# Routing in a fused cross-attention and mixture-of-experts block: full weight rows, moved router steps, earlier row loads

## Chip, cores and metric

One Trainium2 chip, one core. The metric is the device time of one execution in microseconds (us). The kernel is written with explicit instruction queues for each engine, semaphores between them and buffers placed by hand: TensorE (PE), VectorE (DVE), ScalarE (ACT), GpSimd (POOL), and SyncE (SP), which only issues DMAs. All data are fp32, apart from small bf16 masks and counts.

## What is computed

4 x 1024 tokens of 256 values go through gated cross-attention and then through a gated mixture of experts. Cut to what matters:

```
x = x + tanh(g_xattn) * xattn(layernorm(x), ctx)       # 8 heads of 64, 154 context rows per batch, masked
h = layernorm(x)
scores = sigmoid(h @ gate_w.T); sc = scores + e_bias   # 32 experts in 8 groups of 4
group_scores = sum of the 2 best sc of each group; keep 4 groups
topk_idx = 6 best sc in those groups; topk_w = scores[topk_idx]
topk_w = 2.5 * topk_w / (sum(topk_w) + 1e-20)
moe = sum over the 6 experts of topk_w * (relu(h @ up_e.T)^2 @ down_e.T)
shared = relu(h @ shared_up.T)^2 @ shared_down.T
out = x + tanh(g_ffn) * (moe + shared)
```

## The kernel before

The 4096 tokens are 32 tiles of 128 (index T or t); four tiles make a block b (0 to 7). There are three stages.

**Attention loop** (iterations T = 0 to 34, every engine runs its own copy of the loop). PE does, for tile T, `scores(T)`; for T-2 `probs_t` (ten transposes of the probabilities in three groups g = 0, 1, 2) and `heads_out`; for T-3 `attn_out`; for T+2 `queries`. DVE takes the maxima (`maxima`, `scale_maxima`), divides by the sums on some tiles (`normalise`), adds the residual (`residual(T-3)`: x_all, L763, and the statistics of the second norm) and inverts the sums of the exponentials (`invert`, L754). ACT takes the exponentials (`exps`, L530) and copies results out of PSUM. The queries of tile T+1 are saved by ACT at the start of its iteration, ahead of the exponentials.

Into this, one block's second norm and routing are laced, over six iterations:

- T%4 = 2: DVE `norm_out(b)` takes 1/sqrt of the variance by Newton steps and writes four `x_n` tiles (L814). Between those steps the weights of the block before (b-1) are made: a reduction over `picked` (L777), the sum, its inverse, the scaling, and the write to the rows of b-1 (L799), which raises `s_slot`.
- T%4 = 3: PE `normed_2_t(b, 0)` and `(b, 1)` transpose `x_n` into PSUM banks 5 and 4; ACT `save_x2t` (L575) copies both, after the first of its three groups of exponentials. Bank 4 is also that of `probs_t` group 1, which therefore waits for the copies; `logits` follows behind `queries`, and `logits_t` ends the iteration. DVE `router_groups` waits for it, makes scores, biased scores and the groups' sums, and stands ahead of `invert(T)`, thus also ahead of `maxima(T+1)`.
- T%4 = 0: DVE `router_select(b)` finds groups and experts (`sel`, L874).
- T%4 = 1: PE `ranks(b)` (waits for `sel`), then DVE `router_slots(b)`: the place of each token in each expert's region, and `hot` and `picked`, two instructions over 4 x 6 x 32 elements that pick the chosen scores.

**Scatter.** POOL scatters each normed tile six times, once per chosen expert, into `routed_rows` in HBM (L443): 192 scatters of 128 rows. A row is 256 values, 6 keys, 6 weights, 6 destinations, a base and a pad: ROW = 276 words. Six scatters go with each iteration from T = 11 on, tied to PE's and ACT's progress by `slot_step`; behind the loop each is followed by a small memset as a pause (L437).

**Between the stages.** PE does the shared experts of blocks 0 to 4 (`up`, `down`; four instructions of `up(i, s)` and two of `down(i, h)` per block), the routing of block 7, and small products that turn the counts into a table of 224 row tiles (`exp_i`: the expert of each, `row_i`: its first row). As soon as the counts are known (`end_i`), SP stores padding behind each expert's last row (32 DMAs, L357). Then it waits for the scatters of blocks 0 and 1, for `s_row` (the table) and for `s_up` at 20, i.e. for up(4), whose input lies where rows are loaded, and loads rows (`load_rows`, L372).

**Expert loop.** 112 pairs of row tiles. Each engine runs its own copy of the loop over p:

- SP loads the rows of pair p into a ring of six once transposes and `pick_rows` of p-6 are done. Pairs 0 to 7 need the first two blocks' scatters alone, pair 8 and on all.
- PE transposes the rows of p+2 (`rows_t`, L1381), multiplies p by the up weights (L1393) and p-2 by the down weights (L1408). The expert's number comes from a register, four loaded at a time, in every even step. One piece of the shared experts of blocks 3 to 7 is laced in, in about one step of four (L1279, L1289).
- ACT copies the transposed rows (L621), copies the up weights at a register offset (L634) and scales half of the results by the row's weight (L645). Its copy for pair 6 waits for the scatters of blocks 1, 4 and 7.
- DVE does relu and square (L1022, L1024), scales the other half (L1033), adds a token's parts (L1041 to L1046) from about pair 45 on, and in every even step `pick_rows`: from each row's 6 keys it finds which of its six choices this expert is, and takes weight and destination by a product and a reduction.

```python
                V.tensor_tensor(pick[:], r[:, :, R_W:R_W + 2 * TOPK].rearrange("p a (c k) -> p a c k", c=2),
                                is_e[:].unsqueeze(2).broadcast_to([P, 4, 2, TOPK]), ALU.mult)      # L1012
                dve.drain()
                V.tensor_reduce(pair_w[:, q % 8, :, :], pick[:], op=ALU.add, axis=AX_X)            # L1015
```

- POOL scatters the results to `token_parts` (L480); ACT loads a token tile's six parts when all are there. The last four tiles are summed behind the loop with help of PE (L1435).

## Time and profile before

| | |
|---|---|
| median of 3 runs | 779.16 us (779.0 to 780.77) |
| profiled execution | 778.78 us |
| its span | 777.0 us, 17709 instructions |
| PE busy | 706.8 us (91%) |
| DVE busy | 521.5 us (67%) |
| POOL busy | 491.0 us (63%) |
| ACT busy | 454.5 us (58%) |
| DMA | 144.72 MB, mean 186 GB/s |

The chain of work that ended last is 45% PE, 16% DVE, 11% POOL, 7% DMA, 6% ACT; in three stages: attention loop to about 355 us, what lies between to about 440, the expert loop to about 752, and the last sums. In a timeline row stand start and duration in us, engine, line, operation, result and operands, and in square brackets how long the engine was idle before it and what ended that. Rows of waits give the engine and line that waited, for whom, the total in us, how often, and the longest. Lines are those of the kernel before.

### The profile page before, as it was taken

How to read it: one execution, taken by the hardware profiler on the slowest of the kernel's cores; microseconds unless marked ns; L12 is line 12 of the kernel's file. 1: busy time of each engine (PE TensorE's matmuls, PEld its weight loads, DVE VectorE, ACT ScalarE, POOL GpSimd, SP SyncE). 2: the span in 40 equal slices, each digit the busy share in tenths (PEclk: the TensorE clock that was granted, in tenths of full speed). 3: DMA queues.
4: the chain of work that ended last, by engine and by line, in shares of the span. 5: the costliest groups of instructions: out<-in, count | busy, mean ns of one | idle time of the engine just before them, and what ended most of it. 6: DMA issues, size and time to landing. Idle time of an engine off the chain costs nothing.

```text
span 777.0 us, 17709 instructions
## 1 busy us (share of the span) xinstructions
PE 706.8 (91%) x5360; PEld 599.5 (77%) x5360; DVE 521.5 (67%) x1782; ACT 454.5 (58%) x1299; POOL 491.0 (63%) x532
## 2 busy tenths in 40 slices
PE   5978898999899999988999799999999999989977
PEld 4868787788788888766674689988898888978856
DVE  0757568686868686875573255565578888888783
ACT  0267556677777777771524445566755665556620
POOL 1244423466666666575888867777777777767772
PEclk9999999999999999999999899999999999999998
DMA  8960000134222222252829766656699999999864
GB/s 311 375 208 2 1 2 2 52 114 172 89 89 89 89 89 89 102 187 81 309 104 302 226 200 188 207 172 191 197 328 311 319 340 328 302 322 334 269 210 149
DMA packets 78237, 144.72 MB, mean 186 GB/s; under 512 B 13750, under 2 KB 60097, under 8 KB 77120
## 3 DMA queue, kind: packets, MB, share of 16 engines
q1 hardware_dynamic: 51472, 67.46, 27.9%
q0 software_dynamic: 19968, 52.34, 18.3%
q10 hardware_dynamic: 6704, 23.80, 9.4%
q8 instruction: 44, 0.72, 0.4%
q14 instruction: 49, 0.40, 0.2%
HBM read 78.00 MB, written 69.73 MB: 190 GB/s over the span
## 4 chain that ended last, share of the span: by engine, by line
PE 45%; DVE 16%; POOL 11%; DMA 7%; issue 6%; DVEq 6%; ACT 6%; ACTq 1%; SPq 0%; POOLq 0%
PE ps L1408 8%; PE ps L1393 8%; POOL routed_rows L443 7%; PE ps L1195 5%; PE ps L1381 4%; PE ps L1289 4%; DMA mid<-routed_rows 3%; PE ps L1092 3%; PE ps L1205 3%; ACT att L530 3%; POOL bias_o L437 3%; PE ps L1146 2%; PE ps L1182 2%; DMA picked<-in_mask 2%; DVE nmax L745 2%
## 5 line engine op out<-in xcount | busy, mean ns | idle before, releaser
L443 POOL DMA_INDIRECT routed_rows<-x_n,slots x120 | 121.2, 1010 | 69.0 <-issue 23.6
L480 POOL DMA_INDIRECT token_parts<-hid,place x112 | 114.0, 1018 | 43.5 <-issue 27.6
L621 ACT ACTIVATE att<-ps 128x512 f32<-128x512 f32 x106 | 63.3, 597 | 107.5 <-PE ps L1381 101.6
L1408 PE MATMUL ps<-big,att 128*128 x448 | 118.5, 387 | 8.3 <-DVE picked L1033 2.7
L1393 PEld LDWEIGHTS ps<-att 128*128 128x128 f32 x848 | 111.3, 192 | 5.5
L1393 PE MATMUL ps<-att 128*128 128x128 f32 x848 | 111.7, 275 | 0.0
L1408 PEld LDWEIGHTS ps<-big,att 128*128 128x128 f32 x448 | 78.4, 190 | 28.5 <-issue 21.8
L530 ACT ACTIVATE att<-ps,nmax,rstd 128x154 f32<-128x154 f32 x176 | 81.9, 495 | 19.9 <-DVE nmax L750 19.8
L1195 PE MATMUL ps<-att,big 128*64 128x128 f32 x1024 | 70.7, 282 | 18.8 <-DVE x_all L763 13.8
L634 ACT ACTIVATE att<-big 128x256 f32 x224 | 80.2, 408 | 2.4 <-issue 1.8
L1195 PEld LDWEIGHTS ps<-att,big 128*64 128x64 f32 x1024 | 59.9, 139 | 26.8 <-DVE x_all L763 16.0
L1381 PE MATMUL ps<-cst,mid 128*128 128x128 f32 x448 | 69.0, 277 | 10.5 <-DMA mid<-routed_rows 10.5
L547 ACT ACTIVATE att<-ps 128x512 f32<-128x512 f32 (+1 forms) x96 | 48.6, 558 | 32.8 <-PE ps L1182 32.7
L443 POOL DMA_INDIRECT routed_rows<-big,slots x48 | 49.5, 1032 | 26.9 <-issue 9.4
L745 DVE TENSOR_REDUCE nmax<-ps 128x3 f32<-128x462 f32 (+1 forms) x96 | 52.0, 569 | 20.8 <-PE ps L1146 20.8
L1022 DVE TENSOR_SCALAR hot<-ps 128x256 f32<-128x256 f32 x56 | 23.8, 424 | 61.7 <-PE ps L1381 60.4
L1381 PEld LDWEIGHTS ps<-cst,mid 128*128 128x128 f32 x448 | 53.4, 144 | 12.5 <-DMA mid<-routed_rows 6.9
L1092 PE MATMUL ps<-big,hid 128*128 128x128 f32 x512 | 62.9, 276 | 0.0
L1205 PE MATMUL ps<-hid,big 128*128 128x256 f32 x256 | 61.7, 384 | 0.0
L1092 PEld LDWEIGHTS ps<-big,hid 128*128 128x128 f32 x512 | 60.0, 193 | 0.5 <-issue 0.5
L1205 PEld LDWEIGHTS ps<-hid,big 128*128 128x128 f32 x256 | 46.2, 190 | 6.0 <-issue 0.5
L426 POOL TENSOR_TENSOR att<-att,rsum 128x1232 f32<-128x1232 f32 x7 | 15.7, 2246 | 45.7 <-DVE rsum L754 45.7
(254 smaller groups left out, 1463.7 us busy)
## 6 DMA issues: line engine op xcount, KB each, us to landing
mid<-routed_rows SPq DMA_DIRECT2D x224, 138.0 KB
big<-token_parts ACTq DMA_DIRECT2D x19, 768.0 KB
x_n<-token_parts ACTq DMA_DIRECT2D x9, 768.0 KB, 6.2
routed_rows<-pad_row SPq DMA_DIRECT2D x1, 4416.0 KB, 23.9
routed_rows<-pad_row SPq DMA_DIRECT2D x32, 138.0 KB, 2.8
x_all<-in_x SPq DMA_DIRECT2D x4, 1024.0 KB, 13.0
big<-in_x_t SPq DMA_DIRECT2D x4, 1024.0 KB, 15.0
big<-in_w_moe SPq DMA_DIRECT2D x2, 2048.0 KB, 9.1
```

Of the source, the lines that this page charges most:

```text
L443: nc.gpsimd.indirect_dma_start(rows, bass.IndirectOffsetOnAxis(ap=slots[:, t, k:k + 1], axis=0), normed(t), None).then_inc(s_sca[t // TB % ...
L480: nc.gpsimd.indirect_dma_start(parts, bass.IndirectOffsetOnAxis(ap=place[:, p // 2 % 8, p % 2 * 2 + j:p % 2 * 2 + j + 1], axis=0), y_sb[p ...
L530: ins = A.activation(prob[T % 3][:, h * JP:h * JP + J], ps[:, q, i * J:(i + 1) * J], ACT.Exp, bias=nmax[:, T % 2, h:h + 1], scale=rstd1[:, ...
L621: A.activation(xt(p), ps[:, p % 2, :], ACT.Copy).then_inc(s_xts, 1)
L634: ins = A.activation(w_up[p % 2][:, j, :], w_exp[:, bass.ds(e, 1), 0:256].rearrange("p a n -> p (a n)"), ACT.Copy)
L745: V.tensor_reduce(nmax[:, T % 2, h:h + n], ps[:, q, 0:n * J].rearrange("p (a j) -> p a j", a=n), op=ALU.max, axis=AX_X, negate=True)
L1092: ins = M(ps[:, 6, m * P:(m + 1) * P], wq[:, c, m * P:(m + 1) * P], xt_in[:, T, c, :], start=c == 0, stop=c == KC - 1, skip_group_check=True)
L1195: ins = M(ps[h % 2 * DH:(h % 2 + 1) * DH, 7, h // 2 * P:(h // 2 + 1) * P], v_all[b][:, at:at + DH], prob_t[:, c * P:(c + 1) * P], start=c ...
L1205: ins = M(ps[:, 7, 0:D], att_t[:, m * P:(m + 1) * P], wo[:, m, :], start=m == 0, stop=m == MC - 1, skip_group_check=True)
L1381: ins = nc.tensor.transpose(ps[:, p % 2, j * 256 + c * P:j * 256 + (c + 1) * P], ring[:, p % 6, j, c * P:(c + 1) * P], ident)
L1393: ins = M(ps[:, 2 + p % 2, j * P:(j + 1) * P], w_up[p % 2][:, j, c * P:(c + 1) * P], xt(p)[:, j * 256 + c * P:j * 256 + (c + 1) * P], star ...
L1408: ins = M(ps[:, 6 + p % 2, j * D:(j + 1) * D], h_t[:, p % 2, j * P:(j + 1) * P], w_exp[:, bass.ds(e, 1), 256:512].rearrange("p a n -> p (a ...
```

## The change

- A row carries the scaled weights of all 32 experts in place of the 6 chosen ones: ROW goes from 276 to 302 words. `router_slots` makes them (scores times `sel`, sum, inverse, scaling of 4 x 32 elements) and raises `s_slot` itself, at T%4 = 1; `hot`, `picked` and the weights' steps in `norm_out` go. What shared the memory of `hot` and `picked` now lies in two scratch tensors; offsets in `att` move by 104.
- `pick_rows` takes only the destination by product and reduction; the weight is copied from the row at a register offset, the expert's number, for which DVE loads four registers per call.
- `router_groups` is split: `router_scores` stands behind `invert(T)` at T%4 = 3, `router_groups` behind the maxima at T%4 = 0.
- `normed_2_t(b, 1)` uses bank 6, the queries' one (bank 4 for block 7). `probs_t` group 1 no longer waits for the copies; `queries` does, at T%4 = 1, i.e. in the same iteration, and the transposes wait for the queries saved before.
- POOL starts its scatters one iteration sooner, so 48 instead of 54 are left behind the loop.
- Behind the loop PE does block 7's transposes, logits and ranks ahead of parts of down(0), which can be issued in two halves; down(1, 1), down(2, 0) and down(2, 1) come later. DVE's order follows.
- SP starts to load rows after up(3) and waits for up(4) only at pair 3.

The diff, without the sizes and offsets that follow from it and without the parts of `router_slots` where the same steps are laced among the old ones:

```diff
-R_ID, R_W, R_TO, R_BASE, ROW = D, D + TOPK, D + 2 * TOPK, D + 3 * TOPK, D + 3 * TOPK + 2
+R_ID, R_W, R_TO, R_BASE, ROW = D, D + TOPK, D + TOPK + NE, D + 2 * TOPK + NE, D + 2 * TOPK + NE + 2
...
+        def x2t_bank(b, j):
+            return 5 if j == 0 else 6 if b < NBLK - 1 else 4
...
-            sp.wait_ge(s_up, 4 * 5)
+            sp.wait_ge(s_up, 4 * 4)
...
             for p in range(N_PAIRS):
+                if p == 2048 // (2 * ROW):
+                    sp.wait_ge(s_up, 4 * 5)
...
-            for T in range(11):
+            for T in range(10):
...
-            for T in range(11, NT + 2):
+            for T in range(10, NT + 2):
                 for k in range(TOPK):
                     slot_step(T, k)
-                    scatter((T - 11) * TOPK + k)
+                    scatter((T - 10) * TOPK + k)
...
-                V.scalar_tensor_tensor(y, a, 1.5, y, ALU.add, ALU.mult)
-                if b >= 1:
-                    V.tensor_tensor(r[:, :, R_W:R_W + TOPK], w, total[:].unsqueeze(2).broadcast_to([P, TB, TOPK]),
-                                    ALU.mult).then_inc(s_slot, 1)
...
+                newton(mv[:, :, 1], y, a, half, tmp)
...
-            def router_groups(b):
+            def router_scores(b):
                 dve.wait_ge(s_lt, b + 1)
...
+            def router_groups():
...
             def router_slots(b):
+                r = normed_blk(b)
+                w = r[:, :, R_W:R_W + NE]
+                dve.drain()
+                V.tensor_tensor(w, score[:], sel[:], ALU.mult)
+                V.tensor_scalar(r[:, :, R_TO:R_TO + TOPK], cst[:, C_DST:C_DST + TB * TOPK].rearrange("p (t k) -> p t k", t=TB),
+                                float(TB * b * P * TOPK), None, ALU.add)
+                dve.drain()
+                V.tensor_reduce(total[:], w, op=ALU.add, axis=AX_X)
                 dve.wait_ge(s_rk, b + 1)
...
-                V.tensor_tensor(hot[:], key[:].unsqueeze(2).broadcast_to([P, TB, TOPK, NE]),
-                                best[:, :, 0:TOPK].unsqueeze(3).broadcast_to([P, TB, TOPK, NE]), ALU.is_equal)
-                V.tensor_tensor(picked[:], hot[:], score[:].unsqueeze(2).broadcast_to([P, TB, TOPK, NE]), ALU.mult)
...
+                V.tensor_tensor(w, w, total[:].unsqueeze(2).broadcast_to([P, TB, NE]), ALU.mult).then_inc(s_slot, 1)
...
+                if T % 4 == 0 and T >= 8:
+                    router_groups()
...
-                if T % 4 == 3 and T >= 7:
-                    router_groups((T - 7) // 4)
                 if T % 4 == 0 and T >= 8:
                     router_select((T - 8) // 4)
                 if T < NT:
                     invert(T)
+                if T % 4 == 3 and T >= 7:
+                    router_scores((T - 7) // 4)
+            router_scores(7)
+            router_groups()
+            router_select(7)
             add_shared(0, 0)
+            router_slots(7)
             add_shared(0, 1)
-            router_groups(7)
-            router_select(7)
             add_shared(1, 0)
-            router_slots(7)
-            router_weights(7)
-            add_shared(1, 1)
 
             dve.wait_ge(s_cnt, 1)
...
+            add_shared(1, 1)
...
+                dve.load(regs[q % 2], exp_i[0:1, 4 * q:4 * q + 4])
...
-                V.tensor_tensor(pick[:], r[:, :, R_W:R_W + 2 * TOPK].rearrange("p a (c k) -> p a c k", c=2),
-                                is_e[:].unsqueeze(2).broadcast_to([P, 4, 2, TOPK]), ALU.mult)
-                dve.drain()
-                V.tensor_reduce(pair_w[:, q % 8, :, :], pick[:], op=ALU.add, axis=AX_X)
-                dve.drain()
-                V.tensor_tensor(place[:, q % 8, :], pair_w[:, q % 8, :, 1], to_spill[:], ALU.add).then_inc(s_pick, 1)
+                V.tensor_tensor(pick[:], r[:, :, R_TO:R_TO + TOPK], is_e[:], ALU.mult)
+                for j in range(4):
+                    e = dve.snap(regs[q % 2][j], min_val=0, max_val=NE - 1)
+                    V.tensor_copy(pair_w[:, q % 8, j:j + 1], r[:, j, R_W:R_W + NE][:, bass.ds(e, 1)])
+                dve.drain()
+                V.tensor_reduce(picked_to[:], pick[:], op=ALU.add, axis=AX_X)
+                dve.drain()
+                V.tensor_tensor(place[:, q % 8, :], picked_to[:], to_spill[:], ALU.add).then_inc(s_pick, 1)
...
+                if T >= 9 and T % TB == 1:
+                    pe.wait_ge(s_x2t, 2 * ((T - 9) // TB) + 2)
...
-                elif g == 1:
-                    if T >= 5:
-                        pe.wait_ge(s_x2t, 2 * ((T - 1) // TB))
-                else:
+                elif g == 2:
...
-                    pe.wait_ge(s_pt, 3 * min(TB * b + 5, NT))
+                if j == 1 and b < NBLK - 1:
+                    pe.wait_ge(s_q, min(TB * b + 9, NT))
+                elif j == 1:
+                    pe.wait_ge(s_pt, 3 * NT)
...
-            def down(i, h):
-                if h == 0:
-                    pe.wait_ge(s_h, 4 * i + 4)
-                if i == 0:
-                    pe.wait_ge((s_q, s_x1)[h], NT)
-                else:
-                    pe.wait_ge(s_acc, 2 * i - 1 + h)
-                for t in (2 * h, 2 * h + 1):
+            def down(i, h, tiles=(0, 1)):
+                if 0 in tiles:
+                    if h == 0:
+                        pe.wait_ge(s_h, 4 * i + 4)
+                    if i == 0:
+                        pe.wait_ge((s_q, s_x1)[h], NT)
+                    else:
+                        pe.wait_ge(s_acc, 2 * i - 1 + h)
+                for t in [2 * h + a for a in tiles]:
                     for s in range(4):
                         ins = M(ps[:, 6 + h, t % 2 * D:(t % 2 + 1) * D], h_shared[i][:, s, t * P:(t + 1) * P], down_sh[:, s, :],
                                 start=s == 0, stop=s == 3, skip_group_check=True)
-                ins.then_inc(s_dn, 1)
+                if 1 in tiles:
+                    ins.then_inc(s_dn, 1)
...
-            down(0, 0)
             normed_2_t(7, 0)
             normed_2_t(7, 1)
-            down(0, 1)
+            down(0, 0, (0,))
             logits(7)
             up(2, 0)
             logits_t(7)
+            down(0, 0, (1,))
             up(2, 1)
             up(2, 2)
             up(2, 3)
+            down(0, 1, (0,))
+            ranks(7)
+            down(0, 1, (1,))
             down(1, 0)
-            ranks(7)
-            down(1, 1)
-            down(2, 0)
             pe.wait_ge(s_slot, NBLK)
...
-            down(2, 1)
+            down(1, 1)
             pe.wait_ge(s_til, 1)
...
-            for s in range(4):
-                up(4, s)
+            down(2, 0)
+            up(4, 0)
+            up(4, 1)
+            down(2, 1)
+            up(4, 2)
+            up(4, 3)
             pe.wait_ge(s_row, 1)
```

## Rows read from the trace of the kernel before

**Rows 1.** busy time by stretch: us, then each engine, clock, DMA share

```profile
200.00:300.00 100.00, 94.08 (x965) 82.13 (x965) 77.07 (x313) 80.29 (x269) 63.41 (x64) 1.00 0.25 90
420.00:440.00 20.00, 13.78 (x53) 9.13 (x53) 1.81 (x8) 10.61 (x21) 17.85 (x28) 0.83 0.89 270
600.00:700.00 100.00, 95.05 (x612) 83.11 (x611) 82.81 (x239) 59.90 (x147) 71.99 (x71) 1.00 0.96 323
```

**Rows 2.** PE's waits, 100 to 345: total us, times, longest

```profile
PE ps L1195 <- DVE x_all L763: 7.3, 6, 1.3
PE ps L1182 <- ACT mid L575: 5.2, 5, 1.0
PE ps L1240 <- DVE sel L874: 1.9, 5, 0.6
```

**Rows 3.** timeline of POOL: start, us, engine, line, op, tiles, idle before

```profile
367.50 0.96 POOL L443 DMA_INDIRECT routed_rows<-big,slots  x1 [0.30 <-issue]
...
369.01 0.97 POOL L443 DMA_INDIRECT routed_rows<-big,slots  x1 [0.17 <-issue]
```

**Rows 4.** timeline of ACT

```profile
451.03 0.60 ACT L621 ACTIVATE att<-ps 128x512 f32<-128x512 f32 x1 [4.46 <-DMA routed_rows<-att,slots]
```

**Rows 5.** timeline of PE after the loop

```profile
431.64 1.09 PE L1381 MATMUL ps<-cst,mid 128*128 128x128 f32 x4 [4.79 <-DMA mid<-routed_rows]
...
453.45 1.13 PE L1408 MATMUL ps<-big,att 128*128 x4 [1.71 <-ACT hid L645]
```

**Rows 6.** timeline of SP's queue

```profile
406.04 21.04 SPq L357 DMA_DIRECT2D routed_rows<-pad_row  x32
428.01 7.12 SPq L372 DMA_DIRECT2D mid<-routed_rows  x12
```

**Rows 7.** the expert products, L1408: min/median/max ns, first and last start

```profile
L1408 PE MATMUL ps<-big,att x448: 379/379/478, 440.8 to 751.4; 128*128 x150
```

**Rows 8.** PE's waits, 600 to 700

```profile
PE ps L1381 <- DMA mid<-routed_rows: 4.3, 4, 2.1
```

**Rows 9.** DVE's waits, 600 to 700

```profile
DVE hot L1022 <- PE ps L1381: 5.1, 7, 1.6
DVE x_n L1022 <- PE ps L1381: 2.9, 5, 1.0
```

**Rows 10.** timeline of DVE, norm_out of one block

```profile
254.81 0.94 DVE L777 TENSOR_REDUCE weight<-picked 128x24 f32<-128x768 f32 x1
...
257.62 0.16 DVE L803 TENSOR_TENSOR nwt<-rstd 128x4 f32<-128x4 f32 x1
257.86 0.16 DVE L805 TENSOR_TENSOR nwt<-nwt 128x4 f32<-128x4 f32 x1
...
259.13 1.38 DVE L814 TENSOR_SCALAR x_n<-x_all,mv,rstd 128x256 f32<-128x256 f32 x4
```

**Rows 11.** timeline of ACT in the same block

```profile
261.46 0.48 ACT L530 ACTIVATE big<-ps,nmax,rstd 128x154 f32<-128x154 f32 x1 [0.80 <-DVE nmax L750]
...
262.85 1.08 ACT L575 ACTIVATE mid<-ps 128x512 f32<-128x512 f32 x2
```

**Rows 12.** timeline of DVE, from the scores to the residual

```profile
269.41 0.29 DVE L831 TENSOR_SCALAR score<-ps 128x128 f32<-128x128 f32 x1 [4.11 <-PE ps L1233]
...
276.34 0.41 DVE L763 TENSOR_TENSOR x_all<-ps,x_all 128x256 f32<-128x256 f32 x1
```

**Rows 13.** DVE's waits, 140 to 345

```profile
DVE nmax L745 <- PE ps L1146: 2.7, 5, 0.7
```

**Rows 14.** timeline of PE, the counts of the tile table

```profile
404.58 0.41 PE L1344 MATMUL ps<-ones_bf,run 128*128 128x2 bf16 x6 [0.78 <-DVE att L924]
```

**Rows 15.** the page, DMA queues: packets, MB, share of 16 engines

```profile
q1 hardware_dynamic: 51472, 67.46, 27.9%
```

**Rows 16.** timeline of DVE, the product in pick_rows

```profile
651.34 0.21 DVE L1012 TENSOR_TENSOR pick<-mid,is_e 128x48 f32<-128x48 f32 x1
```

**Rows 17.** timeline of PE's weight loads, an even pair

```profile
562.01 0.73 PEld L1408 LDWEIGHTS ps<-big,att 128*128 128x128 f32 x4 [0.28 <-issue]
```

92 lines of the change are left out of this document (23 added, 69 removed).

## Prediction

> **What bounds the kernel now.** The busy times by stretch come first: TensorE (PE) is 94% busy in the attention loop and 95% in the expert loop, only 69% between them [rows 1], so time goes where PE waits, and between the two stages. In the loop PE waits 7.3 us for the residual `x_all` of VectorE (DVE), 5.2 us for ACT's copy of the transposed second norm (`mid`, L575) and 1.9 us for DVE's `sel` [rows 2]: about once each per block of four tiles, in one chain that runs through DVE. After the loop two chains run side by side. GpSimd (POOL) scatters what is left of the 192 row groups, 1.51 us each once the pauses start (367.50 to 369.01) [rows 3]; ACT waits 4.46 us for the last to land, until 451.03 [rows 4]. PE does the shared experts and the routing of block 7, then waits 4.79 us for the first pair's rows (431.64) and later 1.71 us at the expert product of pair 4 [rows 5]. The row loads begin only at 428.01, behind SP's 32 padding stores (406.04 to 427.08) and up(4) [rows 6]. The expert loop then takes 310.6 us for 448 products, four a pair: 2.77 us a pair [rows 7]. It is balanced: in 600 to 700 PE waits just 4.3 us, all for row loads [rows 8], DVE waits 8.0 us [rows 9], DMA is 96% busy [rows 1], and POOL adds its issue time to 72%.
>
> **Attention loop.** Five terms.
> - The weights leave norm_out. Their 0.94 us reduction and the steps laced in run from 254.81 to 257.62; of this the norm's own five steps need 1.2 us at 0.24 us (257.62 to 257.86) and some 0.2 us for the first instructions, so the four `x_n` instructions start at 257.7 instead of 259.13: -1.4 us [rows 10]. The next maxima follow, and behind them ACT's exponentials, which at 261.46 had waited 0.80 us for them; ACT was busy until 260.66, so 0.8 of the 1.4 us arrives. The copies L575 (262.85 to 263.93) move with it and end at 263.1 [rows 11].
> - The transposes move to bank 6. PE's 1.0 us wait for these copies [rows 2] ended at 263.93, with six probability transposes (0.9 us) still to do before the queries. Now those are done during the wait, and the queries start with the copies' end, 263.1 instead of 264.85: -1.75 us for both terms. What the new waits hold up: behind the one for s_q in normed_2_t stand attn_out and all that follows, but ACT copies the queries before it starts the exponentials, so it has ended by 260.66; behind the one at the queries stand logits and heads_out, counted here.
> - Groups behind the maxima. Scores are waited for at 269.41 and the residual that PE needs starts at 276.34, 6.93 us of pure DVE work [rows 12]. The order of that work changes, its sum doesn't: only the reciprocal of `invert` leaves it, -0.15 us. The maxima come 1.4 us sooner, but the next step of PE needs the residual, which hides it; without that cover (the first block, where PE also waited for ACT's exponentials) it is worth 1.3 us.
> - The two 768-element instructions leave router_slots. DVE waits 0.5 us per block for PE right behind them (2.7 us in 5 cases) [rows 13], so nothing is gained there. The new product, reduction and scaling of 128 elements are shorter and stand in the same place.
> - The first scatter comes one iteration sooner. POOL's six fit an iteration as before: nothing by itself.
>
> First block (copies 0.7, maxima 1.3, reciprocal 0.1): -2.1. Five blocks at 1.9: -9.5. Last block, where ACT holds PE and the DVE terms show as 1.2 and 0.2: -1.4. **Sum -13.0 us**. The three waits of rows 2 alone are 14.4. Bounds: -6 if the chains of ACT and DVE put half of it elsewhere, -15 if all goes.
>
> **Between the stages.** Block 7's norm goes ahead of down(0), so its routing ends some 6.5 us sooner, and PE's 0.78 us wait for the weights at 404.58 goes [rows 14]. Two new ones come, by estimate 0.45 us (logits behind ACT's copies) and 1.2 us (tile table, with one product less ahead of it): the shared work ends 0.7 us later. But the counts are ready near 399 instead of 405, SP's 21.04 us of stores end near 420.6 [rows 6], and three pairs load while PE works. Their rows are there when PE asks: the first transposes at 428.3 instead of 431.64, and what came behind them, a second wait for rows and slow steps at a granted clock of 0.83 in 420 to 440, between the levels of 1.2 and 2.4 GHz, after PE's idle time [rows 1, 5], goes too: I put the first expert product at 435.0 instead of 440.8 [rows 7], -5.8 us. Six scatters fewer are left, 48 for 54: 6 x 1.51 = 9.1 us [rows 3], so the last lands at 441.9 (loop gain apart). Pair 6's copy on ACT is due 5.8 us sooner, at 440.8, and waits 1.1 us for it. Before, 4.46 us on ACT cost PE 1.71, so 1.1 costs nothing: -1.7 us [rows 4, 5]. **Sum -7.5 us**; bounds -4 (the loads still late by one wait) and -9.
>
> **Expert loop.** Two costs.
> - Rows grow from 276 to 302 words. Row loads are most of what queue q1 moves here: 67.46 MB in 27.9% of the span, 311 MB per ms [rows 15]. 224 x 128 x 104 B = 3.0 MB more is 9.6 us of all 16 engines; half of the pairs load while DMA is over 90% busy. I take **+4**, bounds 0 (the rest hides it) and +9.6. The scatters' 2.6 MB lie beside POOL's own issue time: nothing, or 1 us in the tail without that cover.
> - pick_rows gets a load of four registers and four copies at register offsets; its product and reduction halve from 48 to 24 elements (0.21 us for the product [rows 16]), about -0.05. No DVE row has a register offset. From below: small instructions with no drain between them start 0.07 us apart, 4 x 0.07 = 0.28. From above: four at a drained step of 0.24 [rows 10] plus the 0.28 us that PE's sequencer loses at such a load [rows 17] = 1.24. I take 0.55 per two pairs, nearer the lower end, since the load falls behind a running instruction of 0.42 us. DVE's waits are 8.0 us in 100, 0.44 us per two pairs [rows 9], so 0.1 us x 34 double pairs (562, where the token sums start, to 751) = **+3** (0 to 27). Before 562 DVE waits longer: nothing. At the very end, where DVE is behind, +0.7. The later pick also delays SP's next row load, inside the 4.
>
> By the Trainium skill (DMA: Bandwidth & Descriptors, "Latency and other measured facts") a `tensor_load` takes at least about 600 ns; PE shows 0.28 us of one. By that rule some 0.2 us more would be bare on DVE per two pairs, and this term would be near +10.
>
> **Sum** against the profiled execution, 778.78 us (0.4 below the median of the runs, 779.16): -13.0 - 7.5 + 4 + 3 + 0.7 = -12.8, **766 us**, and the same for the median.
>
> **Rivals.**
> - *The expert loop pays nothing.* Loads and copies sit in waits: 778.8 - 20.5 = 758 us. For it: PE is the busiest engine. Against it: 0.44 us of slack and 4.3 us of waits for rows already.
> - *The loop gain is half.* ACT, which works without a break from the maxima of one block to the next norm, or the new wait ahead of the queries takes over: -6.5 instead of -13, 773 us.
> - *The expert loop gives much back.* DMA's full 9.6 instead of 4: 771 us; with 0.3 us too much per double pair (10 instead of 3) on top, 778.6, no change.
> - *Slower: register copies make DVE the bound.* Place: pick_rows in pairs 45 to 111. Above 0.44 us per double pair each further 0.1 us costs 3.4 us; the gains of 20.5 less 4.7 are gone at 0.44 + 15.8 / 34 = 0.90 us. At the upper price of 1.24 the loss is 27 us: 785 us. For it: DVE is nearly as full as PE there. Against it: PE pays 0.28 us for the same load, and its products at register offsets nothing visible.
> - *The change does not act as written.* A new wait could keep the old order only at the queries, which is the second rival.
>
> **Chances and range.** About 0.3% (2.3 us) is what a measurement of this kernel can tell from no change. Forecast 0.45 (762 to 770); nothing paid 0.23; half the loop 0.13; much given back (771) 0.10; no change (778.6) 0.03; slower 0.06. So faster by over 0.3% 0.90 (rounded down from the first four), same 0.04, slower 0.06. The range leaves out the slower case, no change and the outer part of the others: 755 to 776.
>
> **What would show it.** Right: no wait of PE for L575 at the transposes, norm_out's `x_n` 1.4 us sooner behind its residual, a block of four tiles 1.9 us shorter, the first row transposes without a DMA wait, the last scatter 9 us nearer to the loop's end, ACT not held by it. Wrong, step by step: blocks as long as before with a new PE wait at the queries; a wait for the tile table over 2 us; pick_rows longer by over 0.7 us with PE waiting for DVE's output; PE waits for row loads well over 4.3 us in a hundred. The whole forecast fails if the expert loop needs over 2.90 us per pair.

## The result, and the profile after

The changed kernel takes 785.73 us, median of 14 runs (782.93 to 790.81); the kernel before took 780.65 beside it. The ratio is 1.008 (95% interval 1.0056 to 1.0104). Forecast were 766 us, a range of 755 to 776 and a chance of 0.06 for slower: wrong in sign and outside the range.

The profiled execution took 784.59 us with a span of 782.8 (before: 778.78 and 777.0). Cut at three places, its 5.8 us more come together like this:

| stretch | before | after | difference | forecast |
|---|---|---|---|---|
| to the loop's last attention product | 369.3 | 358.4 | -10.9 | -13.0 |
| from there to the first expert product | 71.5 | 74.2 | +2.7 | -5.8 |
| first to last expert product | 310.6 | 328.0 | +17.4 | +7 less the 1.7 at pair 6 |
| from there to the end | 25.6 | 22.2 | -3.4 | +0.7 |

So three of the four are wrong, two in sign and one by a factor. The busy time by stretch (us, then each engine, clock, DMA share and GB/s as in [rows 1]) shows where:

```profile
200.00:300.00 100.00, 95.95 (x1011) 85.60 (x1010) 73.67 (x288) 84.00 (x286) 61.91 (x64) 1.00 0.28 100
388.00:414.00 26.00, 25.04 (x93) 15.25 (x92) 8.33 (x22) 6.31 (x11) 23.19 (x35) 1.00 1.04 262
420.00:440.00 20.00, 15.56 (x91) 14.13 (x92) 7.16 (x29) 8.34 (x21) 9.07 (x14) 0.75 0.57 187
600.00:700.00 100.00, 89.27 (x567) 77.39 (x568) 85.79 (x284) 56.58 (x139) 68.07 (x65) 1.00 0.94 309
```

PE is busier in the attention loop (95.95 for 94.08) and less in the expert loop (89.27 for 95.05), where DVE has gone from 82.81 to 85.79. The row 388 to 414 is the stretch of the padding stores, and stands for something new: the DMA engines are full (1.04) and move only 262 GB/s. The kernel before, in the same 26 us around its stores:

```profile
406.00:432.00 26.00, 21.07 (x69) 10.76 (x68) 7.62 (x21) 9.81 (x16) 23.18 (x35) 0.98 0.89 283
```

More busy time, fewer bytes. What that does to the first rows shows in the timelines of SP's queue and of PE after the change (the answers to [rows 5, 6]; L359 padding stores, L374 row loads, L1356 row transposes, L1383 expert products):

```profile
387.92 21.38 SPq L359 DMA_DIRECT2D routed_rows<-pad_row  x32
410.07 23.03 SPq L374 DMA_DIRECT2D mid<-routed_rows  x13
```

```profile
423.74 2.10 PE L1356 MATMUL ps<-cst,mid 128*128 128x128 f32 x8 [7.88 <-DMA mid<-routed_rows]
...
432.55 1.03 PE L1383 MATMUL ps<-big,att 128*128 x4
```

The first row load is issued at 410.07 and the transposes start at 423.74, 13.7 us later; before, 428.01 and 431.64, 3.6 us. Loading sooner was meant to take away PE's wait of 4.79 us, and there is one of 7.88 us in its place.

In the expert loop the line of the products answers to [rows 7], PE's and DVE's waits in 600 to 700 to [rows 8, 9]:

```profile
L1383 PE MATMUL ps<-big,att x448: 379/379/789, 432.6 to 760.6; 128*128 x150
```

```profile
PE ps L1383 <- DVE scratch L1001: 5.7, 4, 1.6
PE ps L1383 <- DVE hid L1001: 5.5, 6, 1.4
PE ps L1356 <- DMA mid<-routed_rows: 0.6, 2, 0.3
```

```profile
DVE is_e L974 <- issue: 3.5, 16, 0.4
```

2.93 us a pair, over the 2.90 at which the prediction said that it would fail. PE no longer waits for row loads (4.3 before, 0.6 now) but 11.2 us for DVE's save of the odd pairs, and DVE's 8.0 us of waits for PE are gone. What DVE does between two pairs is in its timeline, picking and what stands around it:

```profile
687.66 0.42 DVE L992 SCALAR_TENSOR_TENSOR att<-ps,scratch 128x256 f32<-128x256 f32 x1
688.24 0.18 DVE L974 TENSOR_TENSOR is_e<-mid,tile_key 128x24 f32<-128x24 f32 x1 [0.16 <-issue]
688.34 0.16 DVE L976 TENSOR_TENSOR to_spill<-mid,x_n 128x4 f32<-128x4 f32 x1
688.57 0.18 DVE L978 TENSOR_TENSOR pick<-mid,is_e 128x24 f32<-128x24 f32 x1
688.71 0.56 DVE L981 COPY pair_w<-mid 128x1 f32 x4
689.34 0.18 DVE L983 TENSOR_REDUCE picked_to<-pick 128x4 f32<-128x24 f32 x1
689.60 0.16 DVE L985 TENSOR_TENSOR place<-picked_to,to_spill 128x4 uint32<-128x4 f32 x1
689.67 0.42 DVE L1014 TENSOR_TENSOR x_all<-x_all,big 128x256 f32<-128x256 f32 x1
```

and the same of the kernel before:

```profile
650.68 0.42 DVE L1024 SCALAR_TENSOR_TENSOR att<-ps,hot 128x256 f32<-128x256 f32 x1
651.02 0.17 DVE L1008 TENSOR_TENSOR is_e<-mid,tile_key 128x24 f32<-128x24 f32 x1
...
651.98 0.42 DVE L1046 TENSOR_TENSOR x_all<-x_all,x_n 128x256 f32<-128x256 f32 x1
```

From one 256-element instruction to the next: 2.01 us (687.66 to 689.67) where it was 1.30 (650.68 to 651.98), +0.71. Over the double pairs (two pairs, four row tiles, one `pick_rows`) from 24 on it is +0.80 in the median and +0.84 in the mean. The parts can be read off: 0.16 us of bare load in this one (0.26 in the mean, and the 0.08 by which neighbours overlap is lost), and four copies in 0.56 us. The load itself is a row of DVE's sequencer, min/median/max in ns:

```profile
L968 DVEq TENSOR_LOAD <-exp_i x56: 339/348/683, 430.3 to 753.5; - x56
```

348 ns for four registers, most of it beside the running instruction of 0.42 us. The same sequencer has a row for each register offset:

```profile
L980 DVEq FUSED_REGOPS  x224: 67/67/67, 431.4 to 755.1; - x112
```

The copies start 0.135 us apart in the median; in static4 below, whose copies have no offset, it is 0.06.

### The profile page after: what moved, and what is told of

It is laid out like the page before. It is cut to its first block, busy times and chain, and to the rows that moved or that the text cites. A ratio compares the mean times of both kernels' runs of the same rounds, so it can differ in the third digit from the quotient of the medians.

```text
span 782.8 us, 18200 instructions
## 1 busy us (share of the span) xinstructions
PE 706.3 (90%) x5360; PEld 602.6 (77%) x5360; DVE 536.0 (68%) x1990; ACT 453.1 (58%) x1299; POOL 481.1 (61%) x526
## 4 chain that ended last, share of the span: by engine, by line
PE 50%; DVE 23%; DVEq 9%; issue 7%; ACT 4%; DMA 3%; SPq 2%; ACTq 1%
PE ps L1383 7%; PE ps L1368 7%; PE ps L1162 6%; PE ps L1062 4%; PE ps L1172 4%; DVEq L1028 4%; PE ps L1356 3%; PE ps L1260 3%; PE ps L1116 3%; PE ps L1149 3%; ACT att L534 2%; PE ps L1227 2%; DVE big L1009 2%; DMA scratch<-in_mask 2%; DMA mid<-routed_rows 2%
## 5 line engine op out<-in xcount | busy, mean ns | idle before, releaser
L447 POOL DMA_INDIRECT routed_rows<-x_n,slots x120 | 116.8, 973 | 59.5 <-issue 22.5
L484 POOL DMA_INDIRECT token_parts<-hid,place x112 | 112.0, 1000 | 60.9 <-PE ps L1356 32.7
L1383 PE MATMUL ps<-big,att 128*128 x448 | 121.0, 393 | 25.1 <-DVE scratch L1001 11.7
L1383 PEld LDWEIGHTS ps<-big,att 128*128 128x128 f32 x448 | 79.0, 192 | 47.5 <-issue 40.6
L534 ACT ACTIVATE att<-ps,nmax,rstd 128x154 f32<-128x154 f32 x176 | 82.4, 505 | 11.7 <-DVE nmax L754 11.6
L1356 PE MATMUL ps<-cst,mid 128*128 128x128 f32 x448 | 69.0, 278 | 8.5 <-DMA mid<-routed_rows 8.5
L484 POOL DMA_INDIRECT token_parts<-scratch,place x56 | 58.2, 1039 | 27.6 <-PE ps L1356 13.8
L447 POOL DMA_INDIRECT routed_rows<-big,slots x48 | 47.0, 979 | 28.9 <-issue 8.5
L1356 PEld LDWEIGHTS ps<-cst,mid 128*128 128x128 f32 x448 | 53.7, 144 | 10.3 <-issue 8.7
L990 DVE TENSOR_SCALAR scratch<-ps 128x256 f32<-128x256 f32 x56 | 23.8, 424 | 43.8 <-PE ps L1356 41.6
## 6 DMA issues: line engine op xcount, KB each, us to landing
x_all<-in_x SPq DMA_DIRECT2D x4, 1024.0 KB, 12.8
big<-in_w_moe SPq DMA_DIRECT2D x2, 2048.0 KB, 10.9
```

The costliest lines, as they stand in the source:

```text
L447: nc.gpsimd.indirect_dma_start(rows, bass.IndirectOffsetOnAxis(ap=slots[:, t, k:k + 1], axis=0), normed(t), None).then_inc(s_sca[t // TB % ...
L484: nc.gpsimd.indirect_dma_start(parts, bass.IndirectOffsetOnAxis(ap=place[:, p // 2 % 8, p % 2 * 2 + j:p % 2 * 2 + j + 1], axis=0), y_sb[p ...
L534: ins = A.activation(prob[T % 3][:, h * JP:h * JP + J], ps[:, q, i * J:(i + 1) * J], ACT.Exp, bias=nmax[:, T % 2, h:h + 1], scale=rstd1[:, ...
L1356: ins = nc.tensor.transpose(ps[:, p % 2, j * 256 + c * P:j * 256 + (c + 1) * P], ring[:, p % 6, j, c * P:(c + 1) * P], ident)
L1383: ins = M(ps[:, 6 + p % 2, j * D:(j + 1) * D], h_t[:, p % 2, j * P:(j + 1) * P], w_exp[:, bass.ds(e, 1), 256:512].rearrange("p a n -> p (a ...
```

## The experiments

Each group of runs stands beside runs of the kernel before on the same chip. "Ratio" is to those, with its 95% interval. "Rows" is the time from the first row load's issue to the first row transpose (whichever PE waits for last, the rows or its own work before), "tail" the time from block 7's rank products to the first expert product, "loop" from first to last expert product; these three are of one profiled execution each.

| run | median us | ratio | rows | tail | loop |
|---|---|---|---|---|---|
| before (276 words) | 780.65 | 1 | 3.6 | 44.4 | 310.6 |
| after (302 words) | 785.73 | 1.008 (1.0056 to 1.0104) | 13.7 | 51.9 | 328.0 |
| one_copy | 772.21 | 0.9897 (0.9841 to 0.9952) | 10.6 | 48.8 | 313.2 |
| static4 | 772.11 | 0.989 (0.9838 to 0.9943) | 10.7 | 48.8 | 323.0 |
| six_words | 778.2 | 0.9985 (0.9956 to 1.0014) | 6.6 | 44.7 | 316.7 |
| before_302 | 785.94 | 1.0078 (1.0037 to 1.012) | 9.5 | 50.9 | 308.0 |
| load_twice | 782.26 | 1.0018 (0.9982 to 1.0054) | 10.5 | 48.9 | 327.2 |
| load_16 | 784.5 | 1.0047 (1.0009 to 1.0084) | 9.8 | 48.4 | 328.4 |
| act_pick | 770.21 | 0.9827 (0.9784 to 0.987) | 10.4 | 48.6 | 318.6 |
| before_304 | 782.84 | 1.0004 (0.9969 to 1.0038) | 3.5 | 44.0 | 311.1 |
| after_304 | 775.6 | 0.995 (0.9922 to 0.9978) | 6.6 | 42.8 | 328.3 |
| act_304 | 767.19 | 0.9805 (0.9758 to 0.9852) | 6.5 | 43.0 | 320.5 |
| before_300 | 778.5 (one run) | | 4.1 | 47.1 | 310.1 |
| before_298 | 788.31 (one run) | | 8.6 | 50.2 | 314.2 |
| load_hidden | 768.11 | 0.9862 (0.9817 to 0.9907) | 6.5 | 42.9 | 323.5 |
| load_static | 770.52 | 0.9869 (0.983 to 0.9907) | 6.5 | 42.9 | 320.1 |

bank_back and groups_back, read for their attention loop alone, stand in the third group.

**First group: which of the two, DVE or the rows?**

one_copy takes load and register offsets out of DVE:

```diff
-                dve.load(regs[q % 2], exp_i[0:1, 4 * q:4 * q + 4])
...
-                for j in range(4):
-                    e = dve.snap(regs[q % 2][j], min_val=0, max_val=NE - 1)
-                    V.tensor_copy(pair_w[:, q % 8, j:j + 1], r[:, j, R_W:R_W + NE][:, bass.ds(e, 1)])
+                V.tensor_copy(pair_w[:, q % 8, :], r[:, :, R_W])
```

> The changed kernel without its register load on DVE and with one copy of four fixed elements in place of the four register-indexed copies; every row takes the weight of expert 0, so the selection of the right weight is left out. Theory A (DVE's longer weight picking makes DVE the bound of the expert loop: first to last expert product grew by 17.4 us): the loop comes back to about 311 us and the time to 767 to 772, DVE waits for PE again in 600 to 700. Rival B (the 302-word rows cost it in the DMA engines): the loop stays at 325 or more, the time at 783 or more.

static4 keeps four copies, without the load. Both take the weight of expert 0 for every row, so the choice of the right weight is left out:

```diff
-                    V.tensor_copy(pair_w[:, q % 8, j:j + 1], r[:, j, R_W:R_W + NE][:, bass.ds(e, 1)])
+                    V.tensor_copy(pair_w[:, q % 8, j:j + 1], r[:, j, R_W:R_W + 1])
```

> The changed kernel without its register load on DVE, and with its four copies at fixed offsets; the selection of the right weight is left out. Theory A: the load's gap of some 0.3 us of the 0.95 us that a double pair grew by is gone, and 0.65 us is 0.2 us more than the slack of 0.44: the loop takes 315 to 321 us, the time is 773 to 779. If the four copies are the whole cost it stays within 3 us of 785.7; if the load is the whole cost it falls to 768 like the kernel with one copy. Rival B: no change from 785.7.

one_copy: 13.5 us below the changed kernel (10 below the second sample of it that follows), its loop 313.2, DVE waiting for PE again. Theory A holds, though time and loop lie 0.2 and 2 us above what it gave. static4 came out as low as one_copy (772.11, below the 773 to 779 expected), so four copies of 154 ns are not what costs; the load and the offsets are. Its profiled execution was the longest of its six (778.04), with a loop of 323.0, in which PE waited 10.4 us in 560 to 700 for row loads and hardly for DVE: a loop length of one execution carries some 5 us of such waits.

six_words is the kernel before with the order, the bank, the groups and the early loads, but six weights a row, picked as before. Beside the change its diff lacks the hunks on `ROW`, `norm_out`, `router_slots` and `pick_rows`, and this one:

```diff
-            for T in range(11, NT + 2):
+            for T in range(10, NT + 2):
                 for k in range(TOPK):
                     slot_step(T, k)
```

> The kernel before with everything of the change but its rows: six weights a row (276 words), the weights computed in the second norm as before and picked as before; groups behind the maxima, transposes in the queries' bank, the new order between the stages and the earlier first row loads are in. Theory A: the expert loop is as in the kernel before (310.6 us), the attention loop gains some 7 us of its 11, the time is 766 to 772. Theory C (the late landing of the first rows, 13.6 us after their issue, comes from the 1208-byte rows): the first row transposes run within 4 us of the first load's issue, and the time between the start of the last block's shared work and the first expert product is 3 to 5 us shorter than in the changed kernel. Rival D (it comes from loads issued into the padding stores' backlog, whatever the width): no shorter than in the changed kernel by over 1.5 us.

First the rows. They are used 6.6 us after the issue, not within 4, but PE asks for them only then: it does shared work until 425.08 and waits 0.99 us for ACT, not for the rows.

```profile
426.07 1.06 PE L1398 MATMUL ps<-cst,mid 128*128 128x128 f32 x8 [0.99 <-ACT hid L563]
```

By the semaphore of the loads the first pair was there 3.7 us after its issue, at 423.2, although the loads stand behind the padding stores as in the changed kernel. So rival D falls and theory C holds.

The time is 778.2 us, hardly better than before and far from 766 to 772. ACT's timeline shows why. Its copy of pair 6 waits for the last scatter:

```profile
446.80 0.60 ACT L626 ACTIVATE att<-ps 128x512 f32<-128x512 f32 x1 [8.17 <-DMA routed_rows<-att,slots]
```

The kernel before passed this point at 451.03 after 4.46 us [rows 4]. Everything gained by then, 8.0 us at the first expert product (432.8 for 440.8), is cut to 4.2 us (446.80 for 451.03) and to 2.2 at pair 8, because POOL started scattering in the same iteration as before and ends 4.2 us sooner, no more. In the changed kernel, which starts one iteration earlier, the last scatter starts at 428.71 and no row of ACT waits for it. "Nothing by itself", said the prediction of that step; by this trace it is what lets the rest through, though no run moves it alone.

before_302 widens the rows of the kernel before by 26 unused words, and nothing else:

```diff
-R_ID, R_W, R_TO, R_BASE, ROW = D, D + TOPK, D + 2 * TOPK, D + 3 * TOPK, D + 3 * TOPK + 2
+R_ID, R_W, R_TO, R_BASE, ROW = D, D + TOPK, D + 2 * TOPK, D + 3 * TOPK, D + 3 * TOPK + 28
```

> The kernel before with rows of 302 words in place of 276 (26 unused words behind the base flag) and nothing else of the change; two small buffers share others' place for it. Theory A with the prediction's term for the bytes: the expert loop takes 0 to 6 us more than 310.6, the time is 781 to 787. Rival B: the loop grows by 15 us or more, the time is 795 or more. Theory C: the stretch from the first padding store (406) to the first expert product grows by 2 us or more.

+5 us, inside the range for the bytes, but in another place: the expert loop has not grown (308.0), and the tail has grown from 44.4 to 50.9. Rival B falls, theory C holds. Busy time by stretch and PE's timeline of this run:

```profile
406.00:432.00 26.00, 20.10 (x66) 10.15 (x64) 6.94 (x21) 9.81 (x16) 23.18 (x35) 0.93 1.04 276
```

```profile
437.63 1.08 PE L1381 MATMUL ps<-cst,mid 128*128 128x128 f32 x4 [11.54 <-DMA mid<-routed_rows]
```

With rows 9% wider the engines are 17% longer busy (1.04 for 0.89) and move fewer bytes per us than before. Bytes alone don't do that.

**Second group: the load, the copies, and the width's remainder.** load_twice:

```diff
                 dve.load(regs[q % 2], exp_i[0:1, 4 * q:4 * q + 4])
+                dve.load(regs[q % 2], exp_i[0:1, 4 * q:4 * q + 4])
```

> The changed kernel with DVE's register load of each double pair issued twice. Theory A (from pair 48 on DVE is the bound and every 0.1 us on it per double pair counts in full): the load's gap of about 0.3 us is paid once more in each of the last 32 double pairs, the time is 785.7 + 7 to 13, so 793 to 799. Rival (DVE has room, the loop's growth has another cause): 784 to 788.

The trace has 56 loads, not 112: the first of each two, whose registers nothing reads, was not in the program that ran. So this run tells nothing of the theory. It is a second sample of the changed kernel: 782.26 us, 1.0018. Between the two samples the changed kernel is 0.2% to 0.8% slower than before; its loop is the same (327.2), its first rows landed 3 us sooner.

load_16 loads sixteen registers once for four double pairs:

```diff
-                dve.load(regs[q % 2], exp_i[0:1, 4 * q:4 * q + 4])
+                if q % 4 == 0:
+                    dve.load(regs[q // 4 % 2], exp_i[0:1, 4 * q:4 * q + 16])
```

> The changed kernel with one load of sixteen registers for four double pairs in place of one of four for each. Theory A: DVE's extra work of a double pair falls from some 0.8 us to 0.6 us, the time is 775 to 781. If the cost lay in the copies' register offsets alone: 784 to 787. If it lay in the load alone: 772 to 774.

No gain, and a miss: 784.5 for 775 to 781. The load's length goes with its registers:

```profile
L969 DVEq TENSOR_LOAD <-exp_i x14: 1099/1288/1505, 425.3 to 733.6; - x14
```

1288 ns for sixteen against 348 for four is about 80 ns a register: gathered, the load is no cheaper and is longer than what hides it. The three double pairs without a load are short, and ahead of the picking of every fourth DVE stands still for 0.9 to 1.2 us; in the mean the stretch of the fences above is 2.14 us, for 2.17 in the changed kernel. So the time within the rival's 784 to 787 does not say that the offsets alone cost; load_hidden below says that the load does too.

act_pick moves the copies to ScalarE, ahead of its copy of the same tile's expert weights:

```diff
                     e = act.snap(regs[p // 2 % 2][p % 2 * 2 + j], min_val=0, max_val=NE - 1)
+                    A.activation(pair_w[:, p // 2 % 8, p % 2 * 2 + j:p % 2 * 2 + j + 1],
+                                 ring[:, p % 6, j, R_W:R_W + NE][:, bass.ds(e, 1)], ACT.Copy)
```

and lets the load of a ring place wait for them (`sp.wait_ge(s_ewu, p - 5)`).

> The changed kernel with the four weight copies moved from DVE to ScalarE, which holds the same four registers already for the expert weights; DVE has neither load nor copies, the row loads wait for ScalarE's copies too. Theory A: the expert loop takes 310 to 314 us, the time is 769 to 774. Rival (ScalarE's four more instructions of some 0.2 us hold the weights for the first expert product, or the ring): 778 or more.

770.21 us, as expected; the loop is longer than expected (318.6 for 310 to 314).

before_304 is before_302 with two words more (`D + 3 * TOPK + 30`):

> The kernel before with rows of 304 words, 1216 bytes, a multiple of 64, where 302 words are 1208 bytes. Theory E (what the wide rows cost between the stages comes from their address alignment): the packets of a row's size in the stretch of the padding stores take 60 ns or less in the mean as with 1104 bytes (55), not 73; first expert product before 443, time 779 to 783. Rival F (it is the bytes, with the DMA engines full): 70 ns or more, first expert product at 446 or later, time 785 to 788.

```profile
404.00:430.00 26.00, 21.03 (x71) 11.02 (x70) 7.45 (x23) 9.82 (x16) 23.19 (x36) 0.94 0.89 307
```

More bytes than with 302 words, and the share is back at 0.89, the tail at 44.0, the rows there after 3.5 us. Theory E holds as far as this run goes: not the width costs, but a property of 1208 that 1216 has not. The fourth group asks which.

**Third group: both repairs, and the parts of the attention loop.**

> The changed kernel with rows of 304 words (1216 bytes, a multiple of 64) in place of 302. Theory E (alignment): the padding stores' packets take 60 ns or less in the mean, the first row transposes run within 9 us of the first row load's issue (10 to 14 in the changed kernel), the first expert product is 1 to 4 us sooner, and the kernel is 2 to 5 us faster than the changed one, its ratio to the kernel before 0.995 to 1.002. The expert loop still grows by 14 to 18 us against the 310.6 of before. If the bytes count and not the alignment: no gain.

> The changed kernel with ScalarE's weight copies and rows of 304 words. Both theories together: ratio to the kernel before 0.976 to 0.982, 762 to 768 us; faster than either kernel. If ScalarE's copies or the bytes hold the loop: 770 or more.

after_304 is the changed kernel with `ROW` at 304 and the buffers behind it shifted by 8 words: 775.6 us. Two unused words in a row turn a loss of 0.2 to 0.8% into a gain of 0.5%, more than the 2 to 5 us expected. The tail, 48.4 to 51.9 in six runs with 302 words in the changed order, falls to 42.8. PE no longer waits for the first rows; it finds them there when its own work and ACT's copy are done:

```profile
414.08 1.06 PE L1356 MATMUL ps<-cst,mid 128*128 128x128 f32 x8 [0.99 <-ACT hid L562]
```

The first pair's rows were there at 410.3, 2.7 us after the issue at 407.53. Its stretch of padding stores beside the first fence of the changed kernel:

```profile
385.00:411.00 26.00, 25.13 (x93) 15.53 (x92) 8.39 (x23) 6.26 (x12) 23.12 (x35) 1.00 0.91 314
```

Its expert loop is as long as ever (328.3). act_304 has ScalarE's copies as well: 767.19 us, 0.9805 (0.9758 to 0.9852), the fastest version, ahead of both kernels.

bank_back puts the second transposes back in bank 4 with the old waits (not shown), groups_back the groups behind the scores, and both ahead of `invert` as before:

```diff
-            return 5 if j == 0 else 6 if b < NBLK - 1 else 4
+            return 5 - j
```

```diff
-                if T % 4 == 0 and T >= 8:
-                    router_groups()
...
                 if T % 4 == 3 and T >= 7:
                     router_scores((T - 7) // 4)
+                    router_groups()
```

> The changed kernel with the second half of the second-norm transposes in bank 4 again and the waits of the kernel before, so that the probabilities' transposes wait for ScalarE's copies. By the prediction (1.75 us a block) the distance between two blocks' first rank products goes back from 37.87 to 38.9 or more. By the run with six weights a row, in which bank and groups together left the distance at 39.08 beside 39.14: 37.8 to 38.2.

> The changed kernel with the routers' group steps right behind the scores and ahead of the queue's next inversion, as before. By the prediction the maxima cover the groups (nothing a block in either place, some 1.3 us in the first block): distance 37.6 to 38.2. Rival (the groups behind the maxima are what shortens the chain from scores to ranks): 38.7 or more.

Distance between two blocks' first rank products (mean of five), start of the first, and last attention product: before 39.14, 125.1, 369.3; after 37.87, 122.1, 358.4; bank_back 38.39, 120.6, 359.5; groups_back 37.56, 124.8, 358.5; six_words 39.08, 121.2, 364.9. These are single executions, but the distance repeats within 0.11 us in the ten kernels with the changed loop (37.84 to 37.95), while their first ranks lie between 120.5 and 122.4 and their last attention product between 355.2 and 358.9. So the bank is worth 0.5 us a block, between the two expectations (38.9 or more, 37.8 to 38.2); that bank_back ends only 1.1 us later goes with its early start, within that spread. The groups' new place gains 2.7 us in the first block (1.3 forecast), loses 0.3 in each other, and ends even (0.1). PE's waits show where: for `sel` 5.2 us from 100 to 345 in the changed kernel and in bank_back, 1.9 before and in groups_back. With six weights a row the two together do not shorten a block: six_words gains 3.9 of its 4.4 us up to the first ranks. What shortens the blocks from 39.08 to 37.87 is what six_words lacks: the weights taken out of norm_out and router_slots, or the scatters started one iteration sooner; no run separates these.

**Fourth group: what was still open.** Which property of the width (`+ 26` and `+ 24` for the `+ 28` of before_302), and which part of the picking.

> The kernel before with rows of 300 words, 1200 bytes, a multiple of 16 but not of 64. If what matters is that a row begins at a multiple of 16 bytes: padding stores' packets of a row at 57 ns or less in the mean, first row transposes within 5 us of the first row load. If only multiples of 64 (or the 1104 of before by chance) are free of it: 65 ns or more.

> The kernel before with rows of 298 words, 1192 bytes, 8 more than a multiple of 16. If the remainder by 16 bytes matters: 68 ns or more in the mean for the padding stores' packets although there are fewer bytes than in the run with 1200, and the first row transposes 7 us or more behind the first row load. If it is the bytes: as with 1200.

> The changed kernel with rows of 304 words and DVE's register load issued behind the long save of the odd pair before, so that it runs beside that. Beside the changed kernel with 304 words (775.6, ratio 0.995 to before): the gap ahead of the picking (0.16 to 0.27 us) goes, and with DVE as the bound in some 32 double pairs 5 to 9 us: ratio 0.984 to 0.989. If the gap was not on the path: 0.993 or more.

> The changed kernel with rows of 304 words, the load where it is, one of the four copies with its register offset and three at fixed places (weights of expert 0, so the right choice of weight is left out for three tiles in four). Three register operations of 67 ns less a double pair, 0.2 us: 4 to 7 us faster than with all four, ratio 0.986 to 0.990. If the offsets cost nothing: 0.993 or more.

The packets with a row's size in the stretch of the padding stores, from the trace's DMA records (mean and median time of one packet):

| bytes | past a multiple of 16 | runs | mean ns | median ns | DMA share |
|---|---|---|---|---|---|
| 1104 | 0 | before, six_words | 55, 54 | 49 | 0.89, 0.86 |
| 1192 | 8 | before_298 | 71 | 55 | 1.03 |
| 1200 | 0 | before_300 | 60 | 56 | 0.88 |
| 1208 | 8 | before_302, after | 73, 77 | 53, 54 | 1.04 |
| 1216 | 0 | before_304, after_304 | 56, 55 | 53 | 0.91 |

1192 bytes are slower than 1200 and 1216, so it is not the size, and 1200 is no multiple of 64. 1200 stands between (60, not the 57 expected), with its tail at 47.1. The median hardly moves: most packets take what they took, and a part of them much longer (10 to 15% take over 100 ns, where it was 1 to 2%); the 4-byte packets in the same stretch go from 8 to 10 to 14 to 15 ns in the mean, too. Why, the runs don't show.

Two other stretches of the same traces narrow it down. The one store of 4096 padding rows at about 26 us, ahead of all scatters, has the same step: 58 to 61 ns a packet at 1104, 1200 and 1216 bytes, 64 to 68 at 1192 and 1208. The row loads in 600 to 700 have not: 55 to 56 ns at 1104, 60 at 1192 and 1200, 59 to 65 at 1208, 60 to 63 at 1216. So the remainder costs in stores of rows to DRAM; for loads of the same rows these runs show no price.

load_hidden moves the load behind the odd pair's save (0.68 us of DVE):

```diff
+                if p % 2 and p + 1 < N_PAIRS:
+                    dve.load(regs[(p + 1) // 2 % 2], exp_i[0:1, 2 * (p + 1):2 * (p + 1) + 4])
```

The gap ahead of `is_e` is gone, and the kernel takes 768.11, 7.5 us less than after_304. load_static, with the load but three offsets less (0.22 us), takes 770.52, 5.1 less. Both parts count, each for about seven tenths of its own time in 32 double pairs (0.33 x 32 = 10.6; 0.22 x 32 = 7). No run leaves both out on DVE at this width; act_304, with neither but with four more instructions on ScalarE, is at 767.19, only 0.9 below load_hidden. What limits next is in PE's waits of act_304, 545 to 745:

```profile
PE ps L1353 <- DMA mid<-routed_rows: 8.1, 6, 4.5
PE ps L1380 <- DVE scratch L998: 3.2, 2, 2.7
PE ps L1380 <- ACT hid L652: 2.4, 8, 0.6
```

and of the changed kernel in the same stretch:

```profile
PE ps L1383 <- DVE hid L1001: 9.1, 9, 2.1
PE ps L1383 <- DVE scratch L1001: 7.9, 6, 1.6
PE ps L1356 <- DMA mid<-routed_rows: 0.6, 2, 0.3
```

17.5 us for DVE became 8.1 for row loads and 8.8 for both savers. Full DMA engines don't explain the 8.1: in 600 to 700 act_304 has them at 0.93, while before_304, with rows as wide, has them at 0.97 and its PE waits 3.4 us for row loads in 545 to 745. What does stays open.

## Why the prediction was wrong, step by step

Between the forecast of -12.8 us and the measured +5.8 of the profiled executions lie 18.6: 12.1 in the expert loop (DVE's picking), 8.5 between the stages (the width of the rows), 2.1 in the attention loop, less 4.1 at the end.

**Attention loop, -13.0: right in sign, too large; -10.9.** Of the forecast 1.9 us a block 1.27 came. The step that failed is "The order of the work changes, its sum doesn't", with which the groups' new place was put at nothing a block but the reciprocal's 0.15: it costs 0.3, seen in PE's wait for `sel`, in 100 to 345 ([rows 2] before):

```profile
PE ps L1209 <- DVE sel L845: 5.2, 6, 1.2
```

5.2 us for 1.9; with the groups put back it is 1.9 again, and the blocks are 1.58 us shorter than before, against 1.75 for bank and weights. So these two terms were nearly right in sum; the bank's part is 0.5, and the rest is not separated. The copies' wait at the transposes did go, as forecast. The first block gained 3.1 us (2.1 forecast) and the last 1.5 (1.4 forecast, 40.40 to 38.94 us between the ranks); the first block's gain is the groups' for the most part.

**Between the stages, -7.5: wrong, and the step is that wide rows were priced as bytes alone and, here, at nothing.** The order of the work did what was said. With the loop's gain apart, the first padding store came 7.2 us sooner (387.92 for 406.04, 18.1 us, of which 10.9 are the loop's), and ACT's stall at the scatters went (the -1.7 came). But "Their rows are there when PE asks" failed: the stores' packets took 77 ns for 55, and the rows behind them came 13.7 us after their issue. To the first expert product the stretch took 74.2 us, where 65.7 was forecast (71.5 less 5.8). Not the order is at fault, nor the 4.8 MB of stores (32 x 151 KB) right ahead of the loads. In the four kernels with the same order and 304 words the stretch takes 65.0 to 65.3 us and PE waits for no row; with 302 words it takes 70.6 to 74.2 in eight. With the loop's gain apart, the first transposes of after_304 would stand at 427.6 and its first product at 434.3, forecast were 428.3 and 435.0. ACT's wait for the last scatter, forecast at 1.1 us, is 1.9 there. The price that the prediction had for the width was for the expert loop, "I take **+4**". In before_302 the width costs some 5 us, and its tail is 6.5 us longer; the loop paid nothing for it.

**Expert loop, +3 for the picking: the mechanism was seen, the size was off.** The prediction took 0.55 us between bounds of 0.28 and 1.24; 0.84 was measured in the mean. Two pieces were missing from the estimate: the load's bare part (0.34 in the mean with the overlap lost, where it was taken to fall behind a running instruction of 0.42 us) and the 67 ns of each offset. That "its products at register offsets" cost PE "nothing visible" was right, and its products take 379 ns; for copies of 154 ns it did not hold. The other error is the slack: 0.44 us of DVE's waits in a double pair were counted as free. DVE's waits in 545 to 745 fell from 23.6 to 6.5 us, so most were used, yet PE's for DVE rose from 0.9 to 17.5. Read like that, a wait that one pair leaves is not all there for the next; no run tests this by itself. By the rival's own rule, 3.4 us for each 0.1 us above 0.44, 0.84 us would have cost 13.6 us; the loop is 17.4 longer, with the 1.7 of pair 6 already taken off.

That is the "slower" rival in place and mechanism. What stood against it in the changed kernel were 11.6 us (10.9 and 3.4 less 2.7), not the 15.8 of its break-even, so 0.84 us were enough, below the 0.90 given. With 304 words they were 23.4 us in the profiled execution, and the same picking left the kernel faster. The 785 us that the prediction gives for the upper price leave out the 4.7 us that it counts a sentence before; with them it is 790. For a cost known only within a factor of four the rival's chance of 0.06 was low.

By the Trainium skill (DMA: Bandwidth & Descriptors, "Latency and other measured facts") a `tensor_load` takes at least about 600 ns. This case's trace agrees for DVE's first load alone (592 ns); the median is 348 ns for four registers, and 1288 for sixteen. But the rule pointed the right way: with it the term stood near +10, closer to the 17.4 us of the loop than +3.

**The end, +0.7:** the stretch after the last product is 3.4 us shorter instead. No run was made for it; in the others it is between 22.2 and 28.2 us, and what sets it stays open.

**The sum.** after_304 and act_304 undo the two faults one after the other: 785.7, 775.6, 767.2. That act_304 comes within 2 us of the forecast of 766 is in part luck. Its parts in the profiled execution are -10.8 (forecast -13.0), -6.2 (-5.8), +9.9 (+5.3) and +0.9 (+0.7), together -6.2; that execution took 772.55, five more than the median, and had one wait of 4.55 us for a row load. Left open is why its expert loop took 320.5 us and not 311 to 313, with about as much DVE work as before. Open too is what two samples of the changed kernel (785.73 and 782.26) have between them.

## What to carry to other kernels

When a row in DRAM gets wider, look at what its bytes leave over 16 before counting them: here 8 bytes more per row (1216 for 1208) were worth 5 to 10 us, and padding the row was the cheapest repair. The price was in stores, and it reached the kernel because the first loads stood behind them. An engine with little slack takes a register load and offsets badly between short instructions; give them to an engine that holds the registers already, or issue the load behind a long instruction. And read a wait's releaser before calling a transfer late: in after_304 the rows are used 6.5 us after their issue and were there after 2.7, the rest is PE's own work.

## What the runs showed of the hardware

- Stores of rows to DRAM with a row pitch 8 bytes past a multiple of 16 (1192, 1208 bytes): 71 to 77 ns a packet in the mean, DMA share 1.03 to 1.04 at 262 to 277 GB/s. Pitches that are multiples of 16 (1104, 1200, 1216): 54 to 60 ns, 0.86 to 0.91, 281 to 314 GB/s. Loads of the same rows in 600 to 700 show no such step (59 ns at 1208 in before_302, 60 at 1216 in before_304). Other remainders were not run.
- The Trainium skill (DMA: Bandwidth & Descriptors, "How a descriptor splits into AXI transactions") tells what a start off a multiple of 256 bytes costs. By that 1200 and 1208 bytes would be nearly alike, since of their rows at least 15 in 16 and 31 in 32 start off such multiples. The runs do not agree, with 60 and 73 ns, so another property decides here.
- A register load on DVE takes about 80 ns a register (348 ns for 4, 1288 for 16), and an offset from a register 67 ns of the sequencer, which a copy of 154 ns does not hide: such copies start 135 ns apart, without offset 60 to 64. On ScalarE the same 128x1 copy with offset takes 194 ns.
